# Building two edge counts in one PSUM word, eight nodes at a time

## What was changed

Slot keys are laid out as source times 4 plus type, fetched straight from the key array with one indirect DMA per tile (64 slots) instead of two (32 slots each, from eight shifted copies). A product of a node now has 63 columns: 50 for the typed counts, each word holding two types (weights 1 and 256), and 13 for the counts over all types, each word holding two tiles. VectorE makes a one-hot of the tile (26 wide) and multiplies it by the two weights. TensorE makes the products of the lower 64 partitions of eight columns, then those of the upper 64; two PSUM groups alternate. ScalarE alone moves a group, as 16-bit words, in two instructions. The bytes of these words are read in place as fp8 (count times 2^-9), so the layers' products read every second byte.

```diff
-HQ = K * Q + Q
+QH = -(-Q // 2)
+HQ = 2 * Q + QH
...
+UNSCALE = 1.0 / (BYTE_SCALE * H_SCALE)
+TW = 2 * Q * P
+UW = QH * P
 F8 = mybir.dt.float8e4
...
-        wide = sb("wide", [P, Q * Q2 * P], U8)
-        au = wide[:, :].bitcast(F8).rearrange("p (m q n) -> p m q n", m=M, q=Q)
+        wide = sb("wide", [P, Q * UW], U16)
+        au16 = wide[:, :].rearrange("p (n c r) -> p n c r", n=Q, c=QH)
+        au = wide[:, :].bitcast(F8).rearrange("p (n c r e) -> p n c r e", n=Q, c=QH, e=2)
         widef = wide[:, :].bitcast(F32)
 
-        blk = sb("blk", [P, 2, 2, K * Q * P], U8)
-        blk8 = blk[:, :, :, :].bitcast(F8)
+        blk = sb("blk", [P, 2, 2, TW], U16)
...
-            sp.wait_ge(s["keys_out"], 16)
-            copies = shifted.rearrange("(c n) r -> c (n r)", c=COPIES)
-            with sp.Fori(0, COPIES) as c:
-                sp.dma_start(copies[bass.ds(c, 1), :].rearrange("o (a b) -> (o a) b", a=P),
-                             keys_dram[bass.ds(c * STEP, NR * RUN)].rearrange("(a b) -> a b", a=P))\
-                  .then_inc(s["shifted_out"], 16)
-
-            def store(m, half, short=0):
-
-                sp.wait_ge(s["typed_out"], (m + 1) * 32 - short * 8 if short else (m + 1) * 32)
+
+            def store(m, half):
+
+                sp.wait_ge(s["evacuated"], (m + 1) * NG)
                 sp.dma_start(adj[bass.ds(m * 2, 2)].rearrange("b p n -> p b n"), blk[:, half])\
                   .then_inc(s["tile_stored%d" % half], 16)
-                sp.wait_ge(s["all_out"], (m + 1) * 24 - short * 6 if short else (m + 1) * 24)
-                sp.dma_start(wide[:, bass.ds(m * (Q * 2 * P), Q * 2 * P)],
-                             ublk[:, half].rearrange("p q h d -> p (q h d)")).then_inc(s["au_stored%d" % half], 16)
 
...
             for q in range(Q):
-                for half in range(2):
-                    pool.indirect_dma_start(sloti[:, q * SLOTS + half * RUN:q * SLOTS + (half + 1) * RUN], None,
-                                            shifted, bass.IndirectOffsetOnAxis(ap=row_at[:, half, q:q + 1], axis=0))\
-                        .then_inc(s["slots_in0" if q < 2 * FIRST else "slots_in"], 16)
+                pool.indirect_dma_start(sloti[:, q * SLOTS:(q + 1) * SLOTS], None,
+                                        runs, bass.IndirectOffsetOnAxis(ap=row_at[:, q:q + 1], axis=0))\
+                    .then_inc(s["slots_in0" if q < 2 * FIRST else "slots_in"], 16)
...
-            def build(it, first):
+            def build(it2, first=False, halves=(0, 1)):
 
                 for buf in range(2):
-                    pe.wait_ge(s["oh_ready"], it * 2 + (buf + 1))
-                    for g4 in range(4):
-                        g = buf * 4 + g4
+                    it = it2 * 2 + buf
+                    pe.wait_ge(s["oh_ready"], it + 1)
+                    for j in range(2):
                         if not first or buf:
-                            pe.wait_ge(s["typed_out"], it * 8 + (g - 3))
-                            if g4 < 3:
-                                pe.wait_ge(s["all_out"], it * 6 + (buf * 3 + g4 - 2))
-                        for h in range(2):
-                            for i in range(4):
-                                r = g4 * 4 + i
-                                ins = pe.matmul(B[:, 2 * g4 + h, i * HQ:(i + 1) * HQ],
+                            pe.wait_ge(s["evacuated"], it * 2 + (j - 1))
+                        for h in halves:
+                            for i in range(RG):
+                                r = j * RG + i
+                                ins = pe.matmul(B[:, 2 * j + h, i * HQ:(i + 1) * HQ],
                                                 oh_low[64 * h:64 * h + 64, buf, r // 2, :, r % 2],
                                                 oh_high[64 * h:64 * h + 64, buf, r // 2, :, r % 2],
                                                 start=True, stop=True)
                         ins.then_inc(s["ps_ready"], 1)
 
             build(0, True)
-            with pe.Fori(1, 4 * FIRST) as it:
-                build(it, False)
-            pe.wait_ge(s["typed_out"], 32 * FIRST)
-            pe.wait_ge(s["all_out"], 24 * FIRST)
-            pe.wait_ge(s["keys_high"], 2)
+            with pe.Fori(1, NG // 4 + 1) as it2:
+                build(it2)
+            pe.wait_ge(s["codes_made"], 2)
+            pe.wait_ge(s["kt_copied"], G1)
             turn_keys(G1, G2)
+            with pe.Fori(NG // 4 + 1, NG // 4 * FIRST) as it2:
+                build(it2)
             pe.wait_ge(s["inv_made"], 1)
             for i in range(2):
-                ins = pe.transpose(B[0:Q, 1, i * P:(i + 1) * P], inv_any[i], ident)
+                ins = pe.transpose(B[0:Q, 6, i * P:(i + 1) * P], inv_any[i][:, :], ident)
             ins.then_inc(s["inv_psum"], 1)
-            pe.wait_ge(s["inv_sb"], 1)
-            with pe.Fori(4 * FIRST, (M - 1) * 4 + FEW_IT) as it:
-                build(it, False)
-            pe.wait_ge(s["typed_out"], (M - 1) * 32 + FEW_IT * 8)
-            pe.wait_ge(s["all_out"], (M - 1) * 24 + FEW_IT * 6)
-
-
-
-
+            with pe.Fori(NG // 4 * FIRST, NG // 4 * (M - 1)) as it2:
+                build(it2)
+            for it2 in range(NG // 4 * (M - 1), NG // 4 * (M - 1) + FEW_IT):
+                build(it2, halves=(0,))
+            pe.wait_ge(s["evacuated"], ALL_G)
...
-                    edges = au[:, pairs, q, :] if z == SC else au[:, 2 * c, q, 0:FEW]
+                    edges = au[:, 4 * c:4 * c + 4, q // 2, :, q % 2] if z == SC else au[:, 4 * c, q // 2, 0:FEW, q % 2]
...
             def products(q, i, bank, few):
-                a4 = atile[i].bitcast(F8).rearrange("p (k q d) -> p k q d", k=K, q=Q)
+                a4 = atile[i].bitcast(F8).rearrange("p (t q d e) -> p t e q d", t=2, q=Q, e=2)
                 for part in (hi, lo):
-                    ins = pe.matmul(B[:, bank, 0:K * few], part[:, q, :], a4[:, :, q, 0:few],
+                    ins = pe.matmul(B[:, bank, 0:K * few], part[:, q, :], a4[:, :, :, q, 0:few],
                                     start=q == 0 and part is hi, stop=q == last_q and part is lo)
                 return ins
...
-            def pair(m, half, old, its=4):
-
-                if old is not None:
-                    act.wait_ge(s["tile_stored%d" % half], old * 16)
-                    act.wait_ge(s["au_stored%d" % half], old * 16)
-                tiles = blk8[:, half].rearrange("p h (x d) -> p h x d", d=P)
-                for g in range(8 * its):
-                    act.wait_ge(s["ps_ready"], m * 32 + (g + 1))
-                    act.sem_inc(s["passed"], 1)
-                    made = B[:, 2 * (g % 4):2 * (g % 4) + 2, 0:4 * HQ].rearrange("p h (i x) -> p h x i", i=4)
-                    if g % 4 == 3:
-
-                        act.activation(ublk8[:, half].rearrange("p q h d -> p h q d")[:, :, :, 4 * g:4 * g + 4],
-                                       made[:, :, K * Q:HQ, :], ACT.Copy, scale=A_SCALE, saturate=False)
-                    act.activation(tiles[:, :, :, 4 * g:4 * g + 4], made[:, :, 0:K * Q, :], ACT.Copy, scale=A_SCALE,
-                                   saturate=False).then_inc(s["typed_out"], 1)
-
-            pair(0, 0, None)
-            pair(1, 1, None)
+            def move(m, half, g, halves=2):
+
+                act.wait_ge(s["ps_ready"], m * NG + (g + 1))
+                made = B[:, 2 * (g % 2):2 * (g % 2) + halves, 0:RG * HQ].rearrange("p h (i x) -> p h x i", i=RG)
+                typed = blk[:, half, 0:halves, :].rearrange("p h (x r) -> p h x r", r=P)
+                act.activation(typed[:, :, :, RG * g:RG * (g + 1)], made[:, :, 0:2 * Q, :], ACT.Copy)
+                act.activation(au16[:, bass.ds(m * 2, halves), :, RG * g:RG * (g + 1)], made[:, :, 2 * Q:HQ, :], ACT.Copy)\
+                   .then_inc(s["evacuated"], 1)
+
+            for g in range(NG):
+                move(0, 0, g)
+            for g in range(4):
+                move(1, 1, g)
             keys_from(G1, G2)
+            for g in range(4, NG):
+                move(1, 1, g)
             act.wait_ge(s["inv_psum"], 1)
-            act.activation(inv_anyT, B[0:Q, 1, 0:2 * P], ACT.Copy).then_inc(s["inv_sb"], 1)
+            act.activation(inv_anyT, B[0:Q, 6, 0:2 * P], ACT.Copy).then_inc(s["inv_sb"], 1)
             with act.Fori(1, M // 2) as m2:
-                pair(m2 * 2, 0, m2)
-                pair(m2 * 2 + 1, 1, m2)
-            pair(M - 1, 0, M // 2, FEW_IT)
+                for half in range(2):
+                    act.wait_ge(s["tile_stored%d" % half], m2 * 16)
+                    for g in range(NG):
+                        move(m2 * 2 + half, half, g)
+            act.wait_ge(s["tile_stored0"], M // 2 * 16)
+            for g in range(FEW_G):
+                move(M - 1, 0, g, 1)
 
...
             link(dve.tensor_tensor_scan(base[:, 1:Q], shift_q[:, 0:Q - 1], nils[:, 0:Q - 1], 0.0, ALU.add, ALU.add))
-            link(dve.tensor_tensor(ptri, B[:, 2, 0:Q], base, ALU.add))
```

(215 more changed lines are left out.)

98 lines of the change are left out of this document (41 added, 57 removed).

## The computation

```python
h = relu(layernorm(x))                       # layer 0
agg = segment_sum(x[src], dst); mean = agg / max(cnt, 1)      # in _sage_conv, twice
out = mean @ W_l.T + b_l + x @ W_r.T
...
for _ in range(3):                           # layer 1
    t = einsum('nd,kod->kno', h, W_et) + b_et[:, None, :]
    a = segment_sum(t[etypes, src], dst)     # message of the edge's own type
    h = gru_cell(a, h, ...)
return gate * (h @ j_w.T + j_b)              # added to x
```

## Where the time went without the edit

| | before |
|---|---|
| time, median of 3 runs | 1669.26 us (1669.08 to 1669.35) |
| span of the profiled execution | 1667.5 us |
| PE busy (matmul) | 1409.8 us (85%) |
| DVE busy | 710.2 us (43%) |
| ACT busy | 532.0 us (32%) |
| chain, by line | L563 47%, L388 9%, L705 4%, L307 4% |
| message products, L563 | 3750, 818.1 us busy |
| indirect fetch of the slots, L307 | 50 issues, 60.6 us busy |
| stretch 300:340 of the build | DVE busy 39.69 us, ACT 39.70, PE 23.77, granted clock 0.50 |

### Its profile

The page is one execution under the profiler, slowest core; times in us unless marked ns, Lnnn a source line. Parts: engine busy times, 40 slices in busy tenths (PEclk is TensorE's granted clock), DMA queues, the critical chain, the costliest instruction groups (busy, mean ns, idle before and its releaser), DMA issues.

```text
span 1667.5 us, 27346 instructions
## 1 busy us (share of the span) xinstructions
PE 1409.8 (85%) x9752; PEld 844.5 (51%) x9752; DVE 710.2 (43%) x1604; ACT 532.0 (32%) x1016; POOL 101.9 (6%) x85
## 2 busy tenths in 40 slices
PE   3433555555999988999999989999999899999996
PEld 3332555555444444555555555555555555555553
DVE  7879999999486661111111111111111111111113
ACT  0754999999222333111111111111111111111111
POOL 2885000000000000000000000000000000000000
PEclk9995555555899987999999999999999999999997
DMA  6140334243501013323333233333331333333311
GB/s 201 31 185 1 133 162 196 100 195 167 208 1 39 0 40 119 119 118 118 118 125 140 89 118 118 118 121 134 140 142 53 118 118 125 137 144 139 123 39 40
DMA packets 24221, 188.93 MB, mean 113 GB/s; under 512 B 2944, under 2 KB 7161, under 8 KB 11001
## 3 DMA queue, kind: packets, MB, share of 16 engines
q1 hardware_dynamic: 22585, 187.68, 29.4%
q0 software_dynamic: 1600, 0.82, 0.4%
HBM read 133.20 MB, written 47.95 MB: 109 GB/s over the span
## 4 chain that ended last, share of the span: by engine, by line
PE 79%; ACT 5%; DVE 5%; issue 4%; POOL 4%; DMA 2%; SPq 1%; ACTq 0%; DVEq 0%; POOLq 0%
PE banks L563 47%; PE banks L388 9%; ACT d_blk L705 4%; PE banks L578 4%; PE banks L523 4%; PE banks L524 4%; POOL d_wide L307 4%; PE banks L586 2%; PE banks L587 2%; PE banks L589 1%; PE banks L588 1%; DVE d_wide L986 1%; PE banks L455 1%; PE banks L538 1%; PE banks L448 1%
## 5 line engine op out<-in xcount | busy, mean ns | idle before, releaser
L563 PE MATMUL banks<-d_wide,d_rows 128*128 128x512 fp8e4 (+1 forms) x3750 | 818.1, 375 | 3.0 <-DMA d_wide<-adj 1.8
L563 PEld LDWEIGHTS banks<-d_wide,d_rows 128*128 128x128 f16 x3750 | 368.7, 99 | 397.0 <-issue 3.5
L388 PE MATMUL banks<-d_work 64*128 64x125 f16 x3200 | 187.7, 302 | 158.3 <-ACT d_blk L705 106.4
L705 ACT ACTIVATE d_blk<-banks 128x800 fp8e4<-128x800 f32 x400 | 311.4, 856 | 28.6 <-PE banks L388 28.3
L388 PEld LDWEIGHTS banks<-d_work 64*128 64x128 f16 x3200 | 161.6, 134 | 184.6 <-DVE d_ublk L1002 155.0
L1201 DVE SCALAR_TENSOR_TENSOR d_work<-banks,d_bias,d_work 128x128 f32<-128x128 f32 (+1 forms) x75 | 26.1, 348 | 498.6 <-ACT d_work L835 498.6
L834 ACT ACTIVATE d_work<-banks,d_brz 128x128 f32<-128x128 f32 (+1 forms) x75 | 27.4, 365 | 537.9 <-PE banks L589 537.9
L901 DVE TENSOR_TENSOR d_work<-d_iota,d_klow 128x2048 f16<-128x2048 f16 x100 | 121.7, 1217 | 1.0 <-PE banks L388 0.7
L1193 DVE SCALAR_TENSOR_TENSOR d_blk<-banks,d_blk 128x128 f32 x72 | 21.0, 292 | 234.0 <-ACT d_blk L823 234.0
L1002 DVE TENSOR_SCALAR d_ublk<-banks 128x200 fp8e4<-128x200 f32 x300 | 104.5, 361 | 5.8 <-ACT d_blk L705 4.8
L823 ACT ACTIVATE d_blk<-banks 128x128 f32 x72 | 20.0, 278 | 246.1 <-PE banks L571 246.1
(11 more groups left out here) (187 smaller groups left out, 1089.5 us busy)
## 6 DMA issues: line engine op xcount, KB each, us to landing
d_wide<-adj SPq DMA_DIRECT2D x73, 1600.0 KB, 6.8
adj<-d_blk SPq DMA_DIRECT2D x13, 3200.0 KB, 9.5
d_wide<-d_ublk SPq DMA_DIRECT2D x13, 800.0 KB, 10.8
shifted<-keys_dram SPq DMA_DIRECT2D x8, 404.0 KB, 6.4
d_blk<-d_inv_dram SPq DMA_DIRECT2D x2, 1600.0 KB, 9.5
out<-d_xr SPq DMA_DIRECT2D x6, 256.0 KB
d_w<-weights SPq DMA_DIRECT2D x1, 1088.0 KB
d_wide<-dst_r SPq DMA_DIRECT2D x2, 408.0 KB, 4.8
```

The lines of the kernel that those rows point to most:

```text
L388: ins = pe.matmul(B[:, 2 * g4 + h, i * HQ:(i + 1) * HQ], oh_low[64 * h:64 * h + 64, buf, r // 2, :, r % 2], oh_high[64 * h:64 * h + 64, bu ...
L563: ins = pe.matmul(B[:, bank, 0:K * few], part[:, q, :], a4[:, :, q, 0:few], start=q == 0 and part is hi, stop=q == last_q and part is lo)
L705: act.activation(tiles[:, :, :, 4 * g:4 * g + 4], made[:, :, 0:K * Q, :], ACT.Copy, scale=A_SCALE, saturate=False).then_inc(s["typed_out"], 1)
```

## Timing with the edit

The kernel now needs 5.6% less time.

The changed kernel takes 1574.62 us (median of 4 runs, 1573.91 to 1575.77) against 1669.17 us before in the same comparison: ratio 0.9437, 95% interval 0.9424 to 0.9451, faster by 94.6 us. The profiled execution spans 1572.0 us (before: 1667.5). Four marks in the two traces show where the 95.5 us between the profiled executions lie; each is the start of the first instruction of its kind.

What follows compares the result with a forecast made beforehand. ScalarE and VectorE were taken to fill the build while TensorE waits. Shorter steps were to save 61 us and the third pair's earlier start 45 us, the layers costing nothing more: 1563 us, range 1530 to 1600.

Steps and rivals of the forecast that it cites:

- both engines as full: Steady build, before the change: ScalarE and VectorE each busy 39.7 of 40 us in 300:340, TensorE waiting for them.
- The size of the new step: Steady build: a step of 16 slot columns falls from 3.18 us to about 2.45 us.
- the loop over two PSUM groups: Build, TensorE and ScalarE alternating on two PSUM groups: 0.94 + 0.3 + 1.15 = 2.4 us per two groups.
- whichever ends last: Build step: ScalarE about 2.3 us, VectorE about 2.5, PSUM loop 2.4; the last to end sets about 2.45.
- All three terms: Build step: ScalarE's moves about 2.3 us, VectorE's instructions about 2.5 us, loop over two PSUM groups 2.4 us.
- ScalarE's 2.3 us: Build step: two moves of 800 words (0.78 us each) and two of 208 (about 0.37 us).
- The forecast saving of 61 us: Build from the third pair on: 84 steps, each 0.73 us shorter, save 61 us.
- The start of the third pair: Third pair's one-hots start at about 104 us instead of 149.5, unpacking still held by GpSimd's row work: 45 us saved.
- The layers' cost: Layers: the count of products stays, and no added cost was forecast.
- The stride of two bytes: Layers' products: reading operands at a stride of two bytes costs nothing.
- The strongest danger named: Message and layer products, 47% of the chain, read at half rate: 818 us added, about 2380 us; slower overall 0.06.
- The forecast's reason: Layers' products: the build's own operands already have every second element read, so the stride should cost nothing.

## Looking back

### Why the prediction was right in its total, and wrong in how it is made up

**The main cause.** The build's step of 16 slot columns fell from 3.18 to 2.26 us, and its 84 steps from the third pair on make 84 x 0.92 = 77 us of the 80.9 us that the stretch lost, out of 95.5 us in all. It fell because two engines that were both full were relieved together. In the kernel before, with VectorE's three moves of counts left out the time was 1664.7 us, and with half of ScalarE's moves left out 1658.4, against 1668.0; each time the other engine was busy 40 of 40 us. Packing two counts in a word halves ScalarE's large moves, shortens VectorE's one-hots and takes the three moves off VectorE at once. The prediction had read both engines as full, and that was right.

**The size of the new step was off: forecast 2.45 us, measured 2.26.** The prediction let ScalarE, VectorE and the loop over two PSUM groups come out near each other and took 2.45 us, "whichever ends last". The runs tell which: VectorE. Its five instructions take 0.28 + 1.14 + 0.55 + 0.29 = 2.26 us from start to start, with no gap. One more instruction of VectorE in each step made the step 2.54 us and the kernel 30.8 us longer.

All three terms were too high. VectorE's were taken at their busy times, 1.22 us for the wide one-hot, 0.36 for each of three small instructions and 0.3 for the combination; they add up to 2.60 us and were taken as about 2.5. From start to start the wide one takes 1.14 us and the small ones 0.28. The kernel before shows the same overlap: a one-hot of 0.36 us began at 151.56 us, and the next instruction at 151.84. ScalarE's 2.3 us are 36.0 / 40 x 2.26 = 2.03. In the loop, 0.94 + 0.3 us was taken for 16 products with the 59 ns of products of 125 columns, while from the first of 16 products of 63 columns to ScalarE's start it is 253.30 - 252.45 = 0.85 us. The forecast saving of 61 us became 80.9.

**The start of the third pair was off the other way: forecast 104 us, measured 130.2.** The prediction expected fewer fetches to bring the slots early and GpSimd's row work to hold up the unpacking only; it gave no sum for the 104 us, so which part of it fell short can't be said term by term. The runs show two things that it had left out. First, the first pair's build instructions run without a gap now, and GpSimd's twelfth fetch took 14.09 us and ended 0.82 us after the last of them. With VectorE kept waiting until all slots were there, that fetch took 0.94 us; with VectorE's work per step made longer, so that its run ended 2.23 us later, the held fetch ended 2.22 us later. So VectorE's run is the cause. Mending it by a wait gained nothing (1575.0 us, one execution). Second, GpSimd's row work held up the one-hots of the second pair too (8.25 and 9.32 us in place of 0.36 and 0.63). Without the row work the third pair started at 111.7 us, 18.5 us of the missing 26 earlier, and the kernel took 1555.9 us. The other 7.7 us are less than the 13 us by which the fetch was late; no run took away both.

Why this run shuts GpSimd out stays open. In the kernel before, VectorE's moves out of PSUM lay between the one-hots, and the slowest fetch beside them took 2.01 us. With these moves left out of the kernel before, VectorE paused about 0.74 us in most steps, and again no fetch took more than 2.01 us; in its first three steps it ran from 54.39 to 61.42 us almost without a pause, on instructions with two SBUF inputs alone, and let three fetches through in 1.55 to 2.01 us. So the absence of the moves is not enough by itself.

The Trainium skill, "SBUF — State Buffer", section "Who interferes with whom", says that a VectorE instruction with two SBUF inputs contends with a GpSimd instruction that reads SBUF, and that the shared ports are an exclusive lock. The trace agrees: a one-hot (L978), with both inputs in SBUF, began 0.06 us after an instruction of GpSimd's row work (L312, 8.31 us) and took 8.25 us, so that both ended together. The same section infers that `tensor_tensor` leaves GpSimd's writing of DMA descriptors alone; here a fetch was held up for 14.09 us in a run of nothing but two-input instructions, and for the fetch as a whole the measurement decides. The fetch also reads its row numbers in SBUF (d_row_at), and no run tells its reading from its writing.

**The layers' cost was taken as unchanged; layer 0 grew by 4.8 us.** In the two traces the masks of the types (L1121 to L1124) take VectorE 6.7 us (444.46 to 451.18) where they took 2.1 us before (545.76 to 547.84), ahead of a mean that TensorE waits for: its first product with that mean came after 3.76 us of idle time, where the kernel before had none.

```profile
452.68 2.05 PE L433 MATMUL banks<-d_work,d_w 128*128 128x512 f32 x2 [3.76 <-issue]
```

The longer masks, 4.6 us, fit the 4.8 us, and the changed kernel and its four variants all took 224.4 to 226.0 us in this stretch, the kernel before and its two variants 218.9 to 220.9. No run took the masks out; it is argued only.

**The stride of two bytes cost nothing, as forecast.** The strongest danger named was that products would read bytes two apart at half rate and add 818 us. The messages' 3750 products took 819.6 us busy against 818.1, and the stretch from the first of them to the end 1024.2 us against 1024.3. The forecast's reason was that the build's operands already lay two elements apart; the cost came out as forecast, but no run tested the reason.

**The product order, eight nodes at a time, has no part in the gain.** With lower and upper halves interleaved the kernel took 1576.3 us against 1574.6, with overlapping intervals of the ratio, though TensorE was busy 18.9 of 40 us in the build instead of 26.7.

So the total (1563 forecast, 1574.6 measured) came as near as 12 us in part by luck: a build that was 20 us better than forecast met a start of the third pair 26 us worse and layers 5 us worse.

### What to carry to other kernels

Where two engines are both full, price a change by what it takes from both; relief of either alone gave under 0.6% here, of both 4.8% in the build alone. When the step is shortened, price the engine that has no gap left by start-to-start times, then ask which other engine it will keep out: here GpSimd's fetch waited for the end of VectorE's run, and VectorE later for GpSimd's row work. Order on an engine with slack, and the clock it was granted there, moved nothing here.

### What the runs showed of the hardware that was not expected

A gapless run of VectorE instructions with two SBUF inputs each can shut out GpSimd's fetch issue for many instructions on end: 14.09 us instead of 0.94, across some six steps of one-hots. It does not have to: in the first two steps of the same run fetches took 1.24 and 1.95 us. The other way round, a one-hot of 0.36 us took 8.25 us beside one GpSimd instruction over 3200 elements.

TensorE's granted clock in the profiled executions' steady build was 0.50 (1.2 GHz) with the change and 1.00 (2.4 GHz) with the products interleaved, with VectorE's combination issued twice, and with the wait for all slots ahead of the first pair. In the change it fell between 84 and 100 us (0.88 on average there), after TensorE had been idle from about 61 to 86.7 us in the wait for slots; with the products interleaved and with the combination issued twice there was such an idle stretch as well, and the clock stayed at 1.00. The level is not fixed by the kernel: the four executions of the one with interleaved products had a mean clock of 0.979, 0.905, 0.903 and 0.978 and took 1573.5, 1576.1, 1577.2 and 1576.6 us. The step was 2.26 us at 0.50 and, with the same order, at 1.00. What makes the level differ was not tried.
